# Stores, loads and weight casts of a feed-forward and mixer kernel placed one by one

### What does this kernel compute?

```python
# x: (32, 2048, 1024) float32
def ffn(x, w1, b1, w2, b2):                 # w1 1024 x 4096, w2 4096 x 1024
    return relu(x @ w1 + b1) @ w2 + b2

def hawk(x):                                # the mixer
    gate, xa = split(x @ w_in.T, 2)
    xc = causal_depthwise_conv(xa, w_conv) + b_conv      # 4 taps
    forget, inp = split(xc @ w_gates.T + b_gates, 2)
    alpha = exp(-8 * softplus(forget_base) * sigmoid(forget))
    u = sqrt(1 - alpha**2 + 1e-6) * sigmoid(inp) * xc
    h = scan(h = alpha * h + u)             # along the sequence
    return (gelu(gate) * h) @ w_out.T

x = x + 0.5 * ffn(layernorm(x))
x = x + hawk(layernorm(x))
x = x + 0.5 * ffn(layernorm(x))
```

### What does the change do?

The diff has three parts. In the mixer's first tile (t = 0) ScalarE does the eight gelus ahead of the first casts and squares of the norm beside it. GpSimd issues the pieces of the mixer's weight cast one behind the fourth and one behind the eighth granule of the second norm beside a pair, and one behind each of the two norms behind it, instead of four together after all of them. SyncE stores x one chunk behind each of slots 1 to 8 (before: four behind slot 1, four behind slot 5) and loads x one chunk behind each of slots 7 to 14 (before: four behind slot 3, four behind slot 7); the order of the chunks is the same.

```diff
--- before.py
+++ after.py
@@ -757,13 +757,14 @@
                              bias=bconv_t[:, c:c + 1]).then_inc(S.sig("act", "tap", t, c), 1)
                 S.also("taken", *key)
                 S.also("tap", t, c)
-            if beside:
+            if beside and t:
                 for c in range(3):
                     cast_square(beside, c)
             for c in range(KC if t < NT - 1 else KC // 2):
                 gelu_of(t, c)
             if beside:
-                cast_square(beside, 3)
+                for c in range(3 if t else 0, 4):
+                    cast_square(beside, c)
             for c in range(KC):
                 gate(t, "F", c)
                 gate(t, "I", c)
@@ -1509,6 +1510,8 @@
                 for i, n in enumerate(ns):
                     for c in range(firsts if i == 0 else 0, KC):
                         load_granule(n, c)
+                        if i and c % 4 == 3:
+                            next(hawk_weights, None)
                     if left and i == 0:
                         keep(left[0])
                         keep(left[1])
@@ -1520,7 +1523,6 @@
                 for n in behind:
                     for c in range(KC):
                         load_granule(n, c)
-                for _ in range(4):
                     next(hawk_weights, None)
 
 
@@ -1664,12 +1666,10 @@
                     load_slot(f, p, s)
                     if opens_pass:
                         continue
-                    if s in (1, 5):
-                        for c in ((0, 1, 4, 5) if s == 1 else (2, 3, 6, 7)):
-                            store(f, p - 1, c)
-                    if s in (3, 7):
-                        for c in ((0, 1, 4, 5) if s == 3 else (2, 3, 6, 7)):
-                            load(f, p, c)
+                    if 1 <= s < 9:
+                        store(f, p - 1, (0, 1, 4, 5, 2, 3, 6, 7)[s - 1])
+                    if 7 <= s < 15:
+                        load(f, p, (0, 1, 4, 5, 2, 3, 6, 7)[s - 7])
                 if (f, p) == (1, NPAIR - 1):
                     last_stores()
             if f == 0:
```

### Where does the old version spend its time?

The page is one execution under the profiler, slowest core; times in us unless marked ns, Lnnn a source line. Parts: engine busy times, 40 slices in busy tenths (PEclk is TensorE's granted clock), DMA queues, the critical chain, the costliest instruction groups (busy, mean ns, idle before and its releaser), DMA issues.

```text
span 4442.3 us, 64772 instructions; the slowest of 8 cores (4433.7 to 4442.3 us)
## 1 busy us (share of the span) xinstructions
PE 4313.7 (97%) x19736; PEld 1932.8 (44%) x19736; DVE 3175.2 (71%) x4754; ACT 1896.2 (43%) x3101; POOL 335.6 (8%) x708
## 2 busy tenths in 40 slices
PE   8999898989898998999999999999999999999999
PEld 3444343434343444444444444444444444444444
DVE  5568786777777785688887777866767666676755
ACT  5543333444343442666665565542423324242311
POOL 0010101111010000110100100100000000000000
PEclk9999999999999999999999999999999999999999
DMA  8985959595969677133232221566565757656464
GB/s 260 322 276 195 278 190 277 188 287 183 288 177 290 199 267 247 65 103 99 86 96 77 76 86 58 179 221 222 198 232 182 254 186 243 217 199 230 169 226 154
DMA packets 225409, 864.13 MB, mean 195 GB/s; under 512 B 27952, under 2 KB 56624, under 8 KB 219696
## 3 DMA queue, kind: packets, MB, share of 16 engines
q1 hardware_dynamic: 180144, 702.68, 47.9%
q0 software_dynamic: 44928, 157.32, 12.8%
HBM read 721.47 MB, written 159.38 MB: 198 GB/s over the span
## 4 chain that ended last, share of the span: by engine, by line
PE 87%; DMA 8%; DVE 2%; SPq 1%; issue 1%; ACT 1%; DVEq 0%; POOL 0%; ACTq 0%; POOLq 0%
PE ps L493 57%; PE ps L529 24%; PE ps L518 5%; DMA x_s<-x_t 4%; DMA w_t<-ws_s 3%; DVE h_t L1052 1%; SPq L1558 1%; DMA xs_t<-x_s 0%; PE ps L479 0%; SPq L1609 0%; DMA bt_t<-wr 0%; DMA x_t<-x 0%; PE ps L547 0%; SPq L1584 0%; DVE x_t L1135 0%
## 5 line engine op out<-in xcount | busy, mean ns | idle before, releaser
L493 PE MATMUL ps<-bt_t,w_t 128*128 128x512 bf16 x6720 | 1494.7, 384 | 79.7 <-DMA w_t<-ws_s 64.6
L493 PE MATMUL ps<-h_t,w_t 128*128 128x512 bf16 x6720 | 1458.6, 379 | 1.4 <-DMA w_t<-ws_s 1.4
L493 PEld LDWEIGHTS ps<-bt_t,w_t 128*128 128x128 bf16 x6720 | 657.8, 99 | 908.4 <-issue 156.0
L493 PEld LDWEIGHTS ps<-h_t,w_t 128*128 128x128 bf16 x6720 | 657.3, 98 | 794.9 <-issue 2.3
L692 ACT ACTIVATE cp_t<-ps 128x512 f32<-128x512 f32 x720 | 429.1, 597 | 1123.8 <-PE ps L493 1040.8
L1052 DVE SCALAR_TENSOR_TENSOR h_t<-ps,b_t,cp_t 128x512 bf16<-128x512 f32 x720 | 537.8, 750 | 496.6 <-PE ps L493 430.3
L1110 DVE TENSOR_TENSOR x_t<-x_t,ps 128x512 f32<-128x512 f32 x600 | 410.8, 685 | 265.3 <-PE ps L493 264.6
L529 PE MATMUL ps<-h_t,w_t 128*128 128x512 bf16 x2048 | 444.8, 379 | 0.4 <-DVE h_t L1179 0.4
L529 PE MATMUL ps<-bt_t 128*128 128x512 bf16 x1920 | 421.9, 382 | 19.0 <-ACT h_t L725 11.4
L1074 DVE TENSOR_TENSOR h_t<-h_t 128x1024 bf16<-128x1024 bf16 x480 | 309.3, 685 | 24.2 <-ACT h_t L686 8.5
L529 PEld LDWEIGHTS ps<-h_t,w_t 128*128 128x128 bf16 x2048 | 200.4, 98 | 242.2 <-issue 0.8
(11 more groups left out here) (141 smaller groups left out, 3408.1 us busy)
## 6 DMA issues: line engine op xcount, KB each, us to landing
w_t<-ws_s SPq DMA_DIRECT2D x480, 896.0 KB, 5.6
xs_t<-x_s POOLq DMA_DIRECT2D x144, 256.0 KB, 5.1
ws_s<-w_t SPq DMA_DIRECT2D x224, 128.0 KB, 8.0
xe_t<-x_s POOLq DMA_DIRECT2D x112, 256.0 KB, 4.8
x_s<-x_t SPq DMA_DIRECT2D x56, 512.0 KB, 26.0
xout<-x_t SPq DMA_DIRECT2D x56, 512.0 KB, 9.9
x_t<-x_s SPq DMA_DIRECT2D x56, 512.0 KB, 11.0
x_t<-x SPq DMA_DIRECT2D x48, 512.0 KB, 17.6
```

The lines of the kernel that those rows point to most:

```text
L493: ins = e.matmul(ps[bank[key]][:], wsl[r % NW][:, col:col + P], rhs, start=(k == 0 and prod in (P1, P2, P7)), stop=(k == nk - 1), skip_gro ...
```

### How long did it take before?

| | |
|---|---|
| Time, median of 3 runs | 4449.16 us (4446.68 to 4588.87) |
| Profiled execution: its own time, its span | 4444.11 us, 4442.3 us (slowest core; others from 4433.7) |
| TensorE (PE) busy | 4313.7 us, 97% |
| VectorE (DVE) busy | 3175.2 us, 71% |
| ScalarE (ACT) busy | 1896.2 us, 43% |
| DMA traffic | 864.13 MB, mean 195 GB/s |
| Granted TensorE clock, mean of the core | 0.987 |

### What was expected?

TensorE, 97% busy, was taken to bound the kernel, with nearly all other loss at the first feed-forward's seams. 4449 less 80 (seams) less 13 (mixer's first tile) gave 4356 us, between 4335 and 4395.

### Did it help?

Faster: a run takes 2.4% less time than it did.

| | before | after |
|---|---|---|
| Time of the fastest run | 4446.68 us | 4343.64 us |
| Ratio after / before, 95% interval | | 0.9763 (0.9734 to 0.9791) |
| Span of the profiled execution (its own time) | 4442.3 us (4444.11) | 4341.9 us (4343.73) |
| Mean of the eight cores' spans | 4438.6 us | 4336.4 us |
| PE busy; granted clock | 4313.7 us (97%); 0.987 | 4285.9 us (99%); 0.996 |

2.4% less time: 0.9763 of the 4450.61 us that the kernel before took (median of four runs) is 4345 us. The ratios here compare undisturbed runs; in the run with the casts spread alone one die was disturbed while the profile was taken, so its rows are of core 4, on the other die.

What follows compares the result with a forecast made beforehand.

Steps and rivals of the forecast that it cites:

- The seams: First feed-forward, pairs 1 to 5: 95.95 us lost against the sixth pair; spreading the mixer's weight casts regains 80 us.
- the one seam that had no casts: Sixth pair of the first feed-forward: 196.43 us at clock 1.00, same stores, loads, norms and slots, no casts.
- forecast 0.86: DMA share in the five pairs: 0.78 of 215.6 us becomes 0.86 over 196.4 us; fits, but not by much.
- the lower clock: Five slow pairs: TensorE waits 66.0 us for slots; lower clock and dragged steps make the rest of the 96 us.
- Spreading the stores and loads alone is worth almost nothing: Transfers of x at the seams: almost no gain alone, since seams without casts already run at full speed.
- all pieces leave the seam: Mixer weight casts, four per pair: two during the first down product, one later, one in the last, leaving the seam.
- The mixer's first tile: Mixer's first tile: the 11.4 us gelu wait goes, and part of a later 7.6 us wait; 13 us.
- a part of the second wait: Mixer, later copy on ScalarE: TensorE's 7.6 us wait should go in part, within the 13 us.
- The way it could have gone wrong: Casts between granules make VectorE wait, PSUM late in six pairs, seams stay slow: about 4480 us; within 2% 0.40.

### Why was the prediction right, and where one step missed?

**The main cause.** Before, GpSimd issued four casts of the mixer's weights (float32 to bf16, DRAM to DRAM) together at the seam between two pairs of the first feed-forward, just when the stores and loads of x and the first granules of the next norm were there too. Weight slots came late, and TensorE waited 66.0 us for them and ran at a lower granted clock around the waits. The change took the five pairs concerned from 1078.10 to 990.82 us, 87.3 us of the 100.4 us by which the spans differ. With the casts spread alone, the mixer began 68.6 us earlier and the kernel took 0.9871 (0.9806 to 0.9936) of the time before; with the casts merely put elsewhere, still four together, the waits for slots went entirely, with x's transfers as they were (the time did not fall, for a reason told below). The rest of the 87.3 us, 18.7, is what placing x's stores and loads one by one added.

**The seams.** The five pairs lost 96 us against the sixth. The forecast counted on 80 of them, from the one seam that had no casts and lost nothing. Measured: 87.3. The reading was right that the seams lose by the casts, that the DMA engines have room for them elsewhere (share 0.83 over the five pairs, forecast 0.86), and that the lower clock is part of the price: matmuls and waits together fell from 215.6 to 198.2 us a pair, with the clock from 0.96 to 1.00. At one seam before the granted clock was 1.00 from 640 to 680 us, ahead of the waits, and 0.79 and 0.81 in the two stretches of 20 us from 700 us with them. The Trainium skill (TensorE: Matmul & The Clock Gate, "Part 1: The HAM clock gate") has the clock at either 1.2 or 2.4 GHz, by how busy the array has been; the trace agrees as far as it goes, if 0.79 and 0.81 are means of both levels.

**The step that missed: "Spreading the stores and loads alone is worth almost nothing".** It isn't. With the casts left at the seam and only x's transfers placed one by one, the kernel took 4419.67 us, 0.9924 (0.9904 to 0.9943) of the time before. Moving the loads four slots later and leaving them in fours gave nearly the same, 0.9941 (0.9922 to 0.9961): SyncE's queue takes its work in order, a load of x stood in it for the store of the same chunk to land, and meanwhile no weight slot was issued, 17 us at a stretch at the seam near 680 us and 37.9 us of such waits in its 110 us; over the run they came to 278.7 us, 77.0 with the loads four slots later and 82.8 in the changed kernel. At each of the five seams the chain of work that ended last went over the landing of a store, some 29 us. The forecast reasoned from the seams without casts, and these had hidden it, as there a store lands soon enough: at the sixth seam the stores landed after a median of 13.7 us, against 28.1 at a seam with casts, and SyncE waited 4.8 us for them. So x's order costs where the casts make the stores slow. Nor did all pieces leave the seam, as the forecast had it: the changed kernel still has one cast at each, issued beside the first store. On top of the spread casts, x's new order is still worth 18.7 us by the mixer's start (1671.55 to 1652.90), 24.1 on average over the cores (1672.8, cores 4 to 7 alone, to 1648.7). The two effects overlap: 68.6 us for the casts alone and 25.8 us for x alone are 94.4, and both together 87.3. The forecast put all of its 80 us down to the casts, which alone gave 68.6; the total came out near because x's part, put at nothing, was in the measured change too. That much of it is luck.

**The mixer's first tile.** Forecast 13 us, from a gelu that stood behind three casts waiting for granules, and a part of the second wait. From the mixer's first matmul to the one behind the second wait, on the core shown, it measured 14.2 us (87.96 to 73.80), and 13.6 with the gelus moved alone; from the mixer's start to the end of the span it is 12.6 us on average over the cores (2700.3 to 2687.7, and 2687.8 with the gelus moved alone). But the terms differ: the wait of 11.4 us went, the second of 7.6 us stayed to a hundredth, and the other 2.8 us are matmuls that had run at a lower clock around the first wait (the first tile's 128 took 24.34 + 6.24 us before, 27.79 after).

**The way it could have gone wrong.** The forecast named it: casts between a norm's granules in one queue make VectorE wait, PSUM comes free late (in six pairs, it said; the casts go with five). Spread one by one they cost little (VectorE waited 17.0 us for those granules, TensorE 3.5 us for VectorE). Four together in the same place cost everything that the seams gave back: VectorE waited 117.0 us in five waits, TensorE 92.7 us, and the time was 0.9986 of before. The Trainium skill (DMA: Bandwidth & Descriptors, "SWDGE vs HWDGE vs iDMA") has a cast as something that only GpSimd's transfers do, so by it these casts can't leave the granules' queue for SyncE's; no run here tried that. The four granules of one such stretch, issued behind the four casts, landed after a median of 37.9 us, against 4.9 us for the same granules at the same place in the kernel before, while slots in SyncE's queue beside them took 15.2. Within one queue of one DMA engine, the Trainium skill says (the same page, "Two DMAs through the same engine are not ordered"), descriptors start in order; the trace agrees.

**What stays open.** How the last 9 us of the 96 split was not looked into: five pairs of 198.2 us against 196.4. What x's transfers one by one give beyond a mere later place of the loads, with the casts spread, lies between nothing and 17 us: the kernel with spread casts and later loads was measured beside runs of the kernel before that were slower (4454.9 us on average over cores and runs, against 4445.7 beside most others). Stores and loads were not parted. Why a cast holds the DMA engines back as it does was not looked into either.

### What carries over to other kernels?

A lump of background transfers costs where it meets the foreground, and moving the lump only moves the loss: placed at the pair's seam it let TensorE wait 66.0 us for weights, placed in mid-pair it held back a norm's granules for 117.0 us, and spread it cost almost nothing. In a queue that takes its work in order, put a transfer that must wait for another's landing so far behind it that the wait is over, or everything behind it is issued late: four slots later was worth a ratio of 0.9941 here. A seam that runs at full speed shows what the bad seams lack, but not that the other levers at them are worthless: they can be the second half of the same loss.

### What did the runs show of the hardware?

The busy share of the DMA engines said little of what they delivered. With four casts in flight the share was 1.00 and the rate 216 GB/s (mid-pair) and 183 GB/s (20 us at a seam of before, about half of it with the casts in flight); at a seam without casts the share was 1.01 as well, the rate 320 GB/s, and TensorE stood for 0.55 us in 38. So 38 us of full engines need not hold anything up. The rate counts the 512 KB that a cast writes, not the 1 MB of float32 that it reads (the transfers of GpSimd's queue, counted by what they write, make the 157.3 MB of its row on the page). An estimate with the bytes read in place of those written, 2.1 MB more for four casts in 38.2 us, is some 270 GB/s, still under 320. The two stretches differ in their other transfers too, so how much of the rest is the casts is not shown.

Nor did the granted clock simply follow the sum of TensorE's main wait: 42.9 us in 32 waits went with a clock of 0.993 on the core shown, 57.9 us in 13 with 0.989, 66.0 us in 17 with 0.987, but 92.7 us in only five waits with 0.985. By these rows five waits of 18 us or so cost little more clock than 17 waits of 4 us.
